# A count of edges by block and lane on TensorE: its one-hots laid out edge by edge, one VectorE comparison per column of edges

### What is the reference?

```python
# x: (10000, 128), adj: (10000, 10000), edge_index: (2, 524288) with indices up to 32767
h = item_feat @ W_item.T + b_item
x = x + relu(adj @ h + (layernorm(x) @ W_user.T + b_user))
...
a_src, a_dst = (hh * att_src).sum(-1), (hh * att_dst).sum(-1)      # hh: (M, 4, 4), projected layernorm(x)
e = leaky_relu(a_src[src] + a_dst[dst], 0.2)
ee = exp(e - segment_max(e, dst)[dst])
alpha = ee / (segment_sum(ee, dst)[dst] + 1e-16)
agg = segment_sum(hh[src] * alpha[:, :, None], dst)
scores = layernorm(agg).mean over heads                            # (M, 4)
out = x + sum over the best 2 experts of gate * (gelu(y @ W1 + b1) @ W2 + b2)
```

### Which lines change?

`hot_blk` is laid out with the 80 blocks of one edge side by side, so that the weights of a product lie contiguous; before they lay 8 elements apart. For this the one comparison of 640 elements of a group (tensor_tensor of two bf16 tiles, one of them broadcast) becomes eight of 80 elements (tensor_scalar, the block of the edge as an f32 scalar of each partition). The block numbers are kept in f32, in the buffer of `valid`, whose copy to `codeB` is moved ahead for this; `blk_bf` falls away. Batches 11 to 18 take 22 groups each instead of 20, the last one 8 instead of 24.

```diff
-    HIST_N = 20
+    HIST_N = 22
...
+        blk_edge = valid[:, :].bitcast(F32)
...
-        iota_tail = psb("iota_tail", [P, NBLK, HG], BF16)
+        iota_tail = psb("iota_tail", [P, NBLK], BF16)
...
-        hot_blk = psb("hot_blk", [P, 2, NBLK, HG], BF16)
+        hot_blk = psb("hot_blk", [P, 2, HG, NBLK], BF16)
...
-        blk_bf = psb("blk_bf", [P, VC], BF16)
...
+            yield from step(v.tensor_copy(codeB[:, :], valid[:, :]), VC / 2)
             yield from step(v.tensor_scalar(work, dst_i, LO_BITS, None, ALU.logical_shift_right), VC / 2)
-            yield from step(v.scalar_tensor_tensor(out=blk_bf[:, :], in0=clamped, scalar=float(P), in1=work,
+            yield from step(v.scalar_tensor_tensor(out=blk_edge[:, :], in0=clamped, scalar=float(P), in1=work,
...
-            yield from step(v.tensor_copy(codeB[:, :], valid[:, :]), VC / 2)
...
-                            mm = nc.tensor.matmul(hist_ps[:, :], hot_blk[:, idx % 2, :, j],
+                            mm = nc.tensor.matmul(hist_ps[:, :], hot_blk[:, idx % 2, j, :],
...
-                        at_g = (g0 + idx) * HG
-                        key = slice(at_g, at_g + HG) if isinstance(at_g, int) else bass.ds(at_g, HG)
-                        v.tensor_tensor(hot_blk[:, idx % 2, :, :],
-                                        blk_bf[:, key].unsqueeze(1).broadcast_to([P, NBLK, HG]),
-                                        iota_tail[:, :, :], ALU.is_equal).then_inc(s_hot, 1)
+                        for j in range(HG):
+                            at_e = (g0 + idx) * HG + j
+                            edge = blk_edge[:, at_e:at_e + 1] if isinstance(at_e, int) else blk_edge[:, bass.ds(at_e, 1)]
+                            ins = v.tensor_scalar(hot_blk[:, idx % 2, j, :], iota_tail[:, :], edge, None, ALU.is_equal)
+                        ins.then_inc(s_hot, 1)
```

More of the change, by code:

```diff
@@ L300, in prep_steps @@
             yield from step(v.tensor_scalar(lane_edge[:, :], work, -1.0, 0.5, ALU.mult, ALU.add), VC / 2)
+            yield from step(v.tensor_copy(codeB[:, :], valid[:, :]), VC / 2)
             yield from step(v.tensor_scalar(work, dst_i, LO_BITS, None, ALU.logical_shift_right), VC / 2)
-            yield from step(v.scalar_tensor_tensor(out=blk_bf[:, :], in0=clamped, scalar=float(P), in1=work,
+            yield from step(v.scalar_tensor_tensor(out=blk_edge[:, :], in0=clamped, scalar=float(P), in1=work,
                                                    op0=ALU.mult, op1=ALU.add), VC)
             yield from step(v.memset(side_lane[:, 0, 0, :], 0.0))
-            yield from step(v.memset(hot_blk[:, 0, :, 0], 0.0))
+            yield from step(v.memset(hot_blk[:, 0, 0, :], 0.0))
             v.nop().then_inc(s_z, 1)
@@ L458, in _ @@
                                allow_small_or_imprecise_dtypes=True).then_inc(s_pool, 1)
-                nc.gpsimd.iota(iota_tail[:, :, :], [[1, NBLK], [0, HG]], base=P, channel_multiplier=0,
+                nc.gpsimd.iota(iota_tail[:, :], [[1, NBLK]], base=P, channel_multiplier=0,
                                allow_small_or_imprecise_dtypes=True).then_inc(s_pool, 1)
@@ L591, in sem @@
                 return one.enter_context(nc.semaphore(name))
-            osb("raw_starts_here", [P, 32])
+            osb("raw_starts_here", [P, 24])
             raw = osb("raw", [P, NRAW, GR * LW])
@@ L845, in _ @@
                 pe.wait_ge(s_z, 1)
-                nc.tensor.matmul(hist_ps[:, :], hot_blk[:, 0, :, 0], side_lane[:, 0, 0, :], start=True, stop=False,
+                nc.tensor.matmul(hist_ps[:, :], hot_blk[:, 0, 0, :], side_lane[:, 0, 0, :], start=True, stop=False,
                                  skip_group_check=True).then_inc(s_hist, 2)
```

### Where does the old version spend its time?

One profiled execution on the slowest core, in us unless ns is written; L12 is line 12 of the kernel. 1 busy time (PEld: TensorE's weight loads), 2 busy tenths in 40 slices (PEclk: granted clock), 3 DMA queues, 4 the chain that ended last, 5 costly groups with the idle time before them and its releaser, 6 DMA issues. The chain is left out here.

```text
span 2654.3 us, 35640 instructions
## 1 busy us (share of the span) xinstructions
PE 2283.2 (86%) x10080; PEld 1276.1 (48%) x10080; DVE 2025.2 (76%) x3564; ACT 1062.1 (40%) x2939; POOL 1039.0 (39%) x1007
## 2 busy tenths in 40 slices
PE   4498999899899999999999999993477887877877
PEld 4133333334343446555556556573235554555545
DVE  8699999999898975555555555542578888888885
ACT  3101111111111126666657566583244444444442
POOL 6300000000000047776776761003777777666400
PEclk9699999999999999999999999996679988888898
DMA  6699999999999999999999999955122222221210
GB/s 132 167 263 267 263 260 261 252 273 275 252 285 259 280 281 237 221 245 222 218 236 234 219 223 253 211 138 114 10 50 58 42 50 58 57 54 36 55 37 15
DMA packets 872051, 468.79 MB, mean 177 GB/s; under 512 B 83233, under 2 KB 863601, under 8 KB 871362
## 3 DMA queue, kind: packets, MB, share of 16 engines
q1 hardware_dynamic: 444386, 246.59, 39.3%
q10 hardware_dynamic: 396192, 211.20, 34.5%
q0 software_dynamic: 31296, 8.92, 3.5%
HBM read 449.33 MB, written 17.20 MB: 176 GB/s over the span
## 5 line engine op out<-in xcount | busy, mean ns | idle before, releaser
L806 PE MATMUL acc<-turned,h_items 128*128 128x512 f32 (+1 forms) x3120 | 1393.7, 595 | 64.8 <-DVE turned L1058 63.4
L1058 DVE STREAM_TRANSPOSE turned<-raw 128x2048 f32<-128x2048 f32 (+3 forms) x360 | 876.1, 2434 | 302.1 <-PE acc L806 232.8
L806 PEld LDWEIGHTS acc<-turned,h_items 128*128 128x128 f32 x3120 | 576.3, 193 | 743.5 <-issue 571.5
L719 POOL DMA_INDIRECT edge_lists<-pay,slot x480 | 471.3, 982 | 919.7 <-DVEq L373 751.3
L1323 POOL DMA_INDIRECT gath<-node_table,source x480 | 494.2, 1030 | 180.5 <-issue 144.2
L924 ACT ACTIVATE side_lane<-iota_lane,lane_edge 128x128 bf16<-128x128 bf16 x1472 | 443.0, 387 | 149.3 <-DVE turned L1058 80.8
L1688 DVE CUSTOM_DVE_ANT_0 junk<-as_rows,maskT 128x384 bf16<-128x384 f32 x640 | 323.3, 553 | 71.7 <-PE as_rows L1359 66.8
L767 PEld LDWEIGHTS hist_ps<-side_lane,hot_blk 128*80 128x80 bf16 x1472 | 240.4, 238 | 73.2 <-issue 69.1
L767 PE MATMUL hist_ps<-side_lane,hot_blk 128*80 128x128 bf16 x1472 | 228.0, 301 | 6.5 <-ACT side_lane L924 6.5
L1359 PE MATMUL as_rows<-asT,part_sel 96*128 96x384 bf16 x640 | 192.3, 367 | 46.5 <-DVE mx L1688 43.9
L1391 PE MATMUL hid<-yTu,w_sb 128*128 128x512 f32 (+1 forms) x320 | 196.4, 699 | 19.3 <-ACT hidden L1543 17.3
(11 more groups left out here) (269 smaller groups left out, 1858.9 us busy)
## 6 DMA issues: line engine op xcount, KB each, us to landing
raw<-in_adj_dram SPq DMA_DIRECT2D x456, 256.0 KB
raw<-in_adj_dram ACTq DMA_DIRECT2D x456, 256.0 KB
raw<-in_adj_dram ACTq DMA_DIRECT2D x228, 320.0 KB
raw<-in_adj_dram SPq DMA_DIRECT2D x228, 320.0 KB
lane_bc<-edge_lanes SPq DMA_DIRECT2D x20, 768.0 KB, 4.8
edge_lists<-pay,slot POOLq DMA_INDIRECT x480
gath<-node_table,source POOLq DMA_INDIRECT x480, 2.5
x_rows<-x ACTq DMA_DIRECT2D x20, 256.0 KB, 4.6
```

What stands on the lines that cost most here:

```text
L719: nc.gpsimd.indirect_dma_start(lists, bass.IndirectOffsetOnAxis(ap=slot[:, j:j + 1], axis=0), pay[:, j:j + 1], None, bounds_check=NBLK * C ...
L806: mm = nc.tensor.matmul(acc[par][:, 0:cols], h_items[:, COFF[c] + b, :], t[:, 0:cols // 32, b, :], start=False, stop=False, skip_group_che ...
L1058: v.transpose(turned[:, c % NT, 0:n].rearrange("p (g w) -> p g w", g=groups), span[:, 0:groups, piece * nb * 32:(piece + 1) * nb * 32]).th ...
```

### How fast was the old version?

| | before |
|---|---|
| time, median of 3 runs | 2656.41 us (2655.9 to 2659.03) |
| the profiled execution: time, span | 2656.15 us, 2654.3 us |
| busy of the span: PE, VectorE, ScalarE, GpSimd | 86%, 76%, 40%, 39% |
| batch 10's last product starts, batch 18's last product starts | 982.36 us, 1733.87 us |
| batch 19 (the last): its last product starts | 1814.57 us |
| products into hist_ps (L767) | 1472, busy 228.0 us; weight loads 240.4 us |
| comparisons into hot_blk (L1025) | 184, busy 84.7 us, 461 ns each |
| signs into side_lane (L924) | 1472, busy 443.0 us |

### Faster or slower?

New time over old: 0.9677, so faster.

| | before | after |
|---|---|---|
| time, median | 2656.98 us | 2570.54 us |
| ratio, 95% interval | | 0.9677 [0.966, 0.9693] |
| profiled execution: time, span | 2656.15 us, 2654.3 us | 2570.86 us, 2569.0 us |
| batch 10's last product starts | 982.4 us | 980.5 us |
| batches 11 to 18, from last product to last product | 751.5 us | 693.3 us |

The last four rows add up to the spans: −1.9, −58.2, −28.1 and +2.9 make −85.3 us. All of the gain lies in the stage of the count: 7.3 us on average in each of eight batches, 28.1 us in the last.

A forecast was written before the change was run, and what follows sets the result against it. TensorE was taken to bound the stage of the count. Eight batches at 84 us for 93.9 save 80 us and the last batch 18, −98 us in sum, giving 2558 us, range 2525 to 2605.

The forecast's parts named there:

- a group of eight products: Count stage, TensorE: with contiguous weights a group should cost 0.36 to 0.70 us, where it held TensorE 1.08 us.
- The pace of a batch: Batches 11 to 18: from 93.9 us to 80 to 88 us each, taken as 84, saving 80 us over eight.
- the reason given against the low end: ScalarE's signs, about 11 us of other work and issue of 36 loads come near 80 us a batch, making 80 unlikely.
- The jumps back: VectorE's loop over batches 11 to 18: no term for them; the comparisons counted only as 21 us of work, off the path.
- VectorE's price: Count stage: 22 × 8 comparisons at an estimated 0.12 us each add 21 us a batch to some 48, off the path.
- The strongest way to the other side: Comparisons costing 0.29 us make VectorE the bound at 99 us a batch, about 2680 us; chance of slower 0.05.
- The last batch: Batch 19 loses 16 groups and has 8 cheaper ones: 21 us, of which 18 counted, as its loads may take over.
- The loads, not predicted to matter: Count stage: loads run at 226 GB/s beside a bounding TensorE; only in the last batch might they take over.
- the sign and the mechanism: Count stage: faster, by cheaper groups on TensorE; chances 0.92 faster by over 0.2%, 0.03 within, 0.05 slower.
- the sum of −98 us: Whole kernel: 80 us saved in eight batches and 18 in the last, nothing added after it, pass two unchanged.

### Why was the prediction right, and where its terms were off?

The main cause of the gain is the layout of the weights. The prediction held that a group of eight products would cost TensorE 0.36 to 0.70 us with contiguous weights for 1.08 us with weights 8 elements apart, in a stage that TensorE alone bounds. It costs 0.44 to 0.45 us, the median weight load takes 117 ns for 243, and with the strided layout put back, all else as changed, the kernel took 2671 us for 2571 us: 101 us hang on the layout. The Trainium skill, "SBUF — State Buffer", in the section on the DMA port swizzle, says that SBUF has cachelines of 16 bytes and that each access that crosses to a new line pays a penalty. Eight bf16 elements are 16 bytes, so each strided weight lay in a line of its own; the trace agrees that this costs, with 0.135 us for a product with strided and 0.056 us with contiguous weights. The same section counts a stride of 8 bf16 elements as free, which it was not here; no other stride was run, so the line of 16 bytes itself is not shown.

- **The pace of a batch: predicted 84 us, measured 86.7 us in the mean.** A first step that failed is the reason given against the low end. The sum 93.9 − 20 × 1.08 + 22 × 0.44 gives 82.0 us; a batch without a disturbance takes 82.8 us, with TensorE busy 82.1 us of it. The prediction took 84 us because ScalarE's work, the issue of loads included, came to about 80 us. ScalarE is busy 65 us in such a batch, 72.5 us with the issue of its loads, and sets nothing there. Of the 31 us by which the eight batches exceed 82.8 us each, the three batches behind a jump back make 20 us and batch 18 makes 8 us.
- **The jumps back: 17 to 19 us that the prediction put at nothing.** It counted the eight comparisons in place of one as VectorE's own work, off the path, and left out what they do to VectorE's loop; this step failed. The loop becomes long, about 400 recorded instructions a turn of two batches for 90. At each of three jumps back VectorE stands 5.3 to 5.6 us, TensorE idles behind it and then runs at half its clock (0.50 granted, against 1.00) for some microseconds: 88.6 to 90.2 us for such a batch instead of 82.8. With the loop written out, the waits went and the time was 2554 us; with the loop kept and one comparison a group in place of eight, they were gone too and the time was 2557 us. That a load was late was ruled out: asked for half a batch earlier, it left the waits as they were and the time at 2576 us. In each of these waits a DMA packet that carries instructions starts 3.5 to 3.7 us behind VectorE's branch at the end of its loop; with one comparison in the loop the next instruction follows 0.3 to 0.4 us behind the branch, and no such packet lies there. The Trainium skill, "Runtime: NRT & Kernel Launch", section "Instruction fetch mechanics", says that a taken branch to a target outside the two pages of instructions at hand has to fetch it first. The trace agrees, by the packet and by the length of the loop: one of about 90 recorded instructions shows no such wait.
- **VectorE's price: the comparison was put at an estimated 0.12 us, for which the prediction names no row, and takes 0.16 us** (1.30 us for eight). VectorE remains off the path, busy 70 us of 82.8. The strongest way to the other side, comparisons of 0.29 us that make VectorE the bound, did not come.
- **The last batch: predicted −18 us, measured −28.1 us.** Sixteen groups fewer at 1.08 us and eight at 0.64 us less make 22 us. The rest is TensorE's clock, which the prediction left out. TensorE idles as long in both, 6.5 us before and 6.3 us after, nearly all of it for ScalarE's signs. But before, two pairs of such waits (3.8 and 0.9 us, 0.7 and 1.0 us) were followed by stretches at a granted clock of 0.5 to 0.6, where eight matmul records took 3.64 and 4.04 us that otherwise take 2.16. The clock is 0.92 in the mean of this batch before and 1.00 after, an estimated 0.08 × 80.4 = 6.4 us. With 24 groups left in the last batch, contiguous, it still took 75.9 us, with 15.7 us of waits for the signs, and the kernel 2586 us: moving the groups is worth 15.5 us of the 86.
- **The loads, not predicted to matter, show in batch 18:** 90.4 us, and still 90.1 us without the loop. Just then the finished edge lists are read back (issued at 1599 and 1602 us, landed 15 us later), and between 1600 and 1612 us the DMA engines move 155 GB/s, for 248 over the eight batches. That these two belong together was not tried.

So the sign and the mechanism were right, and the sum of −98 us was 12 us too large. That it came so close is in part luck, since two errors went against each other: 22 us too much in the eight batches, 10 us too little in the last, and 1 us outside of both.

### What carries over to other kernels?

Lay the stationary operand of small bf16 products contiguously: here that alone took a product of 128 columns from 0.135 to 0.056 us, and a dearer way of making it cost nothing by its own time, since VectorE had time to spare (busy 70 of 82.8 us), but 17 to 19 us by its longer loop. When one instruction in a loop becomes eight, look at the first instruction behind the jump back, since a long loop can pay there for a wait to which the views give no releaser. Groups of work that are spread over batches should go where no second engine runs short: the short last batch was bound by ScalarE's signs as soon as TensorE's share was cheap.

### What did the runs show of the hardware that was not expected?

- The jump back of a loop of about 400 recorded VectorE instructions costs 5.3 to 5.6 us (4.4 to 5.6 us over the four kernels that have it); that of a loop of about 90 shows no wait. With the instructions of the sequencer the turns are about 880 and 250 to 270 long. A DMA packet that carries instructions starts 3.2 to 3.7 us behind each jump of the long loop.
- The same loads into the same buffers ran at 258 GB/s instead of 268, and the kernel took 2604 us instead of 2557, when a buffer of 2,944 bytes a partition ahead of them moved them on. Both kernels make the one-hots by the same instruction and differ only in where the block numbers are kept and what that moves; which address matters was not tried. The change itself moved the buffers of the loads too, by 4,096 bytes: 2,944 of `blk_bf`, 1,120 of `iota_tail` and 32 of a pad ahead of them that shrinks from 128 to 96 bytes, an edit that the diff shown leaves out. That cost nothing: batches 1 to 10 ran at 267 GB/s before and 268 after.
- A bf16 comparison of 640 elements took 0.45 us with the broadcast on the middle axis and 0.78 us with the block numbers broadcast along the innermost one and the list of blocks along the middle one.
